# An order of their own for the first two segments of a pipelined delta-rule layer

### Which function is being tuned?

```python
def step(Sm, inp):                                   # 512 tokens, one after another, 16 batches x 16 heads
    qi, ki, vi, bi = inp
    Sk = jnp.einsum('bhkv,bhk->bhv', Sm, ki)
    Sm = Sm + bi[..., None, None] * (ki[..., :, None] * (vi - Sk)[..., None, :])
    return (Sm, jnp.einsum('bhkv,bhk->bhv', Sm, qi))
...
x = rmsnorm(hidden_states, ln1)                      # (16, 512, 128), dk = 8
q = l2norm(silu(x @ Wq).reshape(B, S, H, dk))
k = l2norm(silu(x @ Wk).reshape(B, S, H, dk))
v = silu(x @ Wv).reshape(B, S, H, dk)
beta = sigmoid(x @ Wb)
o = delta_rule(q, k, v, beta).reshape(B, S, D)
h = hidden_states + o @ Wo
y = rmsnorm(h, ln2)
h = h + silu(y @ Wg) * (y @ Wu) @ Wd                 # attention layer's output
...
w1 = layernorm(hidden_states + h)
out = layernorm(w1 + fp8_linear(w1))                 # quantised 128 x 128 linear with a bias
```

### What does the change do?

The loop starts at s = 0, and what the iterations -4 to -1 did is written out in `first_segments` on each engine. In it each tensor of segments 0 and 1 has its own store, issued as soon as it is there, and its own load; half of the first x is loaded from ScalarE's queue; ScalarE runs one Silu on one element ahead of everything; k's weights are loaded before q's. The rows and the solve of segment 0, and the copy of u, run on VectorE instead of GpSimd (and ScalarE); GpSimd scales q of segment 0 after that. The one semaphore for stores and the one for loads become three each (q, k, v; beta; head sums). The later iterations use the same store and load functions: there, too, a tensor waits for its own producer, the head sums are loaded first, and VectorE's normalisation waits for the head sums alone.

```diff
+        def prepare(eng, tt, n, par, normed):
+
+            wuv, kbv = wu_rows[par], kb_rows[par]
+            eng.wait_ge(raw_in, (n + 1) * LANE_DMAS)
+            eng.wait_ge(norm_ok, normed)
+            wait(eng, scan_ok, done(n - 1) * SEG_OPS)
+            wait(eng, u_ok, done(n - 1))
+            scaled(tt, wuv, 1, rs_qk[:, 1]).then_inc(rows_ok, 1)
+            eng.wait_ge(beta_in, (n + 1) * LANE_DMAS)
+            eng.wait_ge(rows_ok, n * 3 + 1)
+            tt(kbv[:], wuv[:, :, :, 0:DK], per_token(beta[:]), ALU.mult).then_inc(rows_ok, 1)
+            eng.wait_ge(rows_ok, n * 3 + 2)
+            wait(eng, pair_ok, n)
+            wc = wuv[:].rearrange("p (c i) s e -> p c i s e", i=C)
+            kc = kbv[:].rearrange("p (c i) s e -> p c i s e", i=C)
+            for j in range(C - 1):
+                rows = pair_prod[:, :, PAIR_ROW[j]:PAIR_ROW[j + 1], :]
+                tt(rows.rearrange("p c (i s) e -> p c i s e", s=SL), wc[:, :, j + 1:C, :, 0:DK],
+                   kc[:, :, j:j + 1].broadcast_to([P, NCH, C - 1 - j, SL, DK]), ALU.mult).then_inc(pprod_ok, 1)
...
+        def solve(eng, tt, n, par):
+
+            wc = wu_rows[par][:].rearrange("p (c i) s e -> p c i s e", i=C)
+            eng.wait_ge(pair_ok, n + 1)
+            eng.wait_ge(v_ok, n + 1)
+            for j in range(C - 1):
+                shape = [P, NCH, C - 1 - j, SL, 2 * DK]
+                coef = pair[:, :, PAIR_ROW[j]:PAIR_ROW[j + 1]].rearrange("p c (i s) -> p c i s", s=SL)
+                tmp = solve_tmp[:, :, 0:C - 1 - j]
+                wait(eng, solve_ok, n * SOLVE_OPS + 2 * j)
+                tt(tmp, coef.unsqueeze(4).broadcast_to(shape), wc[:, :, j:j + 1].broadcast_to(shape),
+                   ALU.mult).then_inc(solve_ok, 1)
+                eng.wait_ge(solve_ok, n * SOLVE_OPS + 2 * j + 1)
+                tt(wc[:, :, j + 1:C], wc[:, :, j + 1:C], tmp, ALU.subtract).then_inc(solve_ok, 1)
...
-        qkv_loads = [(ln1c[:], ln1.rearrange("(p a) -> p a", a=1)), (wq[:], Wq), (wk[:], Wk), (wv[:], Wv), (wb[:], Wb)]
+        qkv_loads = [(ln1c[:], ln1.rearrange("(p a) -> p a", a=1)), (wk[:], Wk), (wq[:], Wq), (wv[:], Wv), (wb[:], Wb)]
...
+            def store_projection(n, i):
+
+                sp.wait_ge(qkv_ok, n * 5 + i + 1)
+                wait(sp, raw_in, n * LANE_DMAS)
+                which = (1, 0, 2)[i]
+                sp.dma_start(d_qkv[which].rearrange("b h d t -> (h d) b t"),
+                             qkvT[:, which, :].rearrange("p (b t) -> p b t", b=NB)).then_inc(qkv_out, 16)
+
+            def store_beta(n):
+                sp.wait_ge(qkv_ok, n * 5 + 5)
+                wait(sp, beta_in, n * LANE_DMAS)
+                sp.dma_start(d_stat[0].rearrange("b h t -> h b t"),
+                             betaT[:].rearrange("p (b t) -> p b t", b=NB)).then_inc(beta_out, 16)
+
+            def store_head_sums(n):
+                sp.wait_ge(ssT_ok, n + 1)
+                wait(sp, sums_in, n * LANE_DMAS)
+                for i in range(2):
+                    row = P // 2 + i * 2 * H
+                    sp.dma_start(d_stat[1 + i].rearrange("b h t -> h b t"),
+                                 ssT[row:row + H, :].rearrange("p (b t) -> p b t", b=NB)).then_inc(sums_out, 16)
+
+            def load_head_sums(n, begun):
+                sp.wait_ge(sums_out, (n + 1) * 32)
+                wait(sp, norm_ok, begun)
+                for sl in range(SL):
+                    lanes = slice(sl * LB, (sl + 1) * LB)
+                    sp.dma_start(sumsq[:, 0:QK].rearrange("p (n s t) -> p n s t", n=2, s=SL)[:, :, sl, :],
+                                 d_stat[1:3, lanes].rearrange("n b h t -> (b h) n t")).then_inc(sums_in, 16)
+
+            def load_raw(n):
+                sp.wait_ge(qkv_out, (n + 1) * 48)
+                wait(sp, rows_ok, n * 3)
+                wait(sp, v_ok, n)
+                for sl in range(SL):
+                    lanes = slice(sl * LB, (sl + 1) * LB)
+                    sp.dma_start(raw[:, :, sl, :, :].rearrange("p n d t -> p n (d t)"),
+                                 d_qkv[:, lanes].rearrange("n b h d t -> (b h) n (d t)")).then_inc(raw_in, 16)
+
+            def load_beta(n):
+                sp.wait_ge(beta_out, (n + 1) * 16)
+                wait(sp, rows_ok, n * 3)
+                for sl in range(SL):
+                    lanes = slice(sl * LB, (sl + 1) * LB)
+                    sp.dma_start(beta[:, sl, :], d_stat[0, lanes].rearrange("b h t -> (b h) t")).then_inc(beta_in, 16)
...
             def body(s, par, pair_of, has):
                 if has(4):
-                    wait(sp, xn_ok, done(s + 3))
-                    load_x(xa[par], (s + 4) * T, x_in[par])
+                    wait(sp, xn_ok, s + 3)
+                    load_x(sp, xa[par], s + 4, range(R), x_in[par])
                 if has(-1):
                     load_residual(s - 1)
                     sums_to_tokens(s - 1)
                 if has(2):
-                    sp.wait_ge(qkv_ok, (s + 3) * 5)
-                    wait(sp, raw_in, (s + 2) * LANE_DMAS)
-                    for n in range(3):
-                        sp.dma_start(d_qkv[n].rearrange("b h d t -> (h d) b t"),
-                                     qkvT[:, n, :].rearrange("p (b t) -> p b t", b=NB)).then_inc(qkv_out, 16)
-                    sp.dma_start(d_stat[0].rearrange("b h t -> h b t"),
-                                 betaT[:].rearrange("p (b t) -> p b t", b=NB)).then_inc(qkv_out, 16)
-                if has(2):
-                    sp.wait_ge(ssT_ok, s + 3)
-                    wait(sp, raw_in, (s + 2) * LANE_DMAS)
-                    for n in range(2):
-                        row = P // 2 + n * 2 * H
-                        sp.dma_start(d_stat[1 + n].rearrange("b h t -> h b t"),
-                                     ssT[row:row + H, :].rearrange("p (b t) -> p b t", b=NB)).then_inc(qkv_out, 16)
-                if has(2):
-                    sp.wait_ge(qkv_out, (s + 3) * OUT_DMAS)
-                    wait(sp, rows_ok, done(s + 2) * 3)
-                    wait(sp, v_ok, done(s + 2))
-                    wait(sp, norm_ok, norm_begun(s))
-                    for sl in range(SL):
-                        lanes = slice(sl * LB, (sl + 1) * LB)
-                        sp.dma_start(sumsq[:, 0:QK].rearrange("p (n s t) -> p n s t", n=2, s=SL)[:, :, sl, :],
-                                     d_stat[1:3, lanes].rearrange("n b h t -> (b h) n t")).then_inc(raw_in, 16)
-                        sp.dma_start(beta[:, sl, :],
-                                     d_stat[0, lanes].rearrange("b h t -> (b h) t")).then_inc(raw_in, 16)
-                        sp.dma_start(raw[:, :, sl, :, :].rearrange("p n d t -> p n (d t)"),
-                                     d_qkv[:, lanes].rearrange("n b h d t -> (b h) n (d t)")).then_inc(raw_in, 16)
+                    for i in range(3):
+                        store_projection(s + 2, i)
+                    store_beta(s + 2)
+                    store_head_sums(s + 2)
+                    load_head_sums(s + 2, norm_begun(s))
+                    load_raw(s + 2)
+                    load_beta(s + 2)
...
-            every_iteration(sp, body, {FIRST + 1: lambda: load(qkv_loads, qkv_w_in),
-                                       FIRST + 2: lambda: load(loads, w_in)})
+            def first_segments():
+                load_x(sp, xa[0], 0, range(R // 2), x_in[0])
+                load(qkv_loads, qkv_w_in)
+                load_x(sp, xa[1], 1, range(R), x_in[1])
+                load(loads, w_in)
+                sp.wait_ge(xn_ok, 1)
+                load_x(sp, xa[0], 2, range(R), x_in[0])
+                store_projection(0, 0)
+                store_projection(0, 1)
+                store_head_sums(0)
+                store_projection(0, 2)
+                store_beta(0)
+                load_head_sums(0, 0)
+                load_raw(0)
+                load_beta(0)
+                sp.wait_ge(xn_ok, 2)
+                load_x(sp, xa[1], 3, range(R), x_in[1])
+                store_projection(1, 0)
+                store_projection(1, 1)
+                store_projection(1, 2)
+                store_beta(1)
+                store_head_sums(1)
+                load_head_sums(1, norm_begun("first"))
+                load_raw(1)
+                load_beta(1)
+
+            first_segments()
+            every_iteration(sp, body)
...
+            def first_segments():
+                for n in range(2):
+                    transpose_xn(n, 0)
+                    for i in range(3):
+                        project(n, i)
+                    sum_heads(n)
+                    project(n, 3)
+                    if n == 0:
+                        transpose_w8()
+                transpose_xn(2, 0)
+
+            first_segments()
+            every_iteration(pe, body, {1: lambda: pe.wait_ge(w_scaled, 9)})
...
+            load_x(sc, xa[0], 0, range(R // 2, R), x_in[0])
             sc.wait_ge(init_ok, 3)
...
+            def negate_v(n):
+
```

(188 more changed lines are left out.)

### What does the profiler show before the change?

One profiled execution on the slowest core, in us unless ns is written; L12 is line 12 of the kernel. 1 busy time (PEld: TensorE's weight loads), 2 busy tenths in 40 slices (PEclk: granted clock), 3 DMA queues, 4 the chain that ended last, 5 costly groups with the idle time before them and its releaser, 6 DMA issues.

```text
span 637.1 us, 8918 instructions
## 1 busy us (share of the span) xinstructions
PE 489.5 (77%) x2121; PEld 304.3 (48%) x2121; DVE 538.9 (85%) x1451; ACT 414.7 (65%) x1283; POOL 472.8 (74%) x343
## 2 busy tenths in 40 slices
PE   2742454788779888888888888888889878789872
PEld 1210143555355555464555555555555454557541
DVE  3025999998899899989899999999999899987676
ACT  4544143456649788796969797979696748373573
POOL 1043768685798989798989898989898898946430
PEclk9777667799789999898999999999999889799996
DMA  4464505353533536261716262626253532021112
GB/s 124 61 124 100 116 1 91 87 90 89 89 90 66 113 59 136 52 142 28 149 37 114 67 122 74 122 74 113 65 98 81 94 86 61 7 52 32 17 34 50
DMA packets 205716, 51.07 MB, mean 80 GB/s; under 512 B 163168, under 2 KB 205408, under 8 KB 205664
## 3 DMA queue, kind: packets, MB, share of 16 engines
q1 hardware_dynamic: 205376, 50.37, 37.5%
q10 hardware_dynamic: 288, 0.13, 0.1%
HBM read 27.93 MB, written 22.54 MB: 79 GB/s over the span
## 4 chain that ended last, share of the span: by engine, by line
PE 39%; POOL 25%; DVE 17%; issue 10%; ACT 5%; SPq 1%; DMA 1%; POOLq 0%; ACTq 0%; DVEq 0%
PE ps_p L420 16%; POOL qs_prod L299 9%; POOL wu_rows L1066 7%; POOL solve_tmp L1063 7%; DVE states L1341 4%; PE ps_z L539 4%; PE ps_g L436 3%; DVE ws_prod L1325 3%; DVE outer_bank L1332 3%; PE ps_g L437 3%; PE ps_x L436 2%; DVE scan_bank L1330 2%; PE ps_p L437 2%; PE ps_h L539 2%; PE ps_g L397 2%
## 5 line engine op out<-in xcount | busy, mean ns | idle before, releaser
L420 PE MATMUL ps_p<-qs_prod,ident 128*128 128x256 f32 x496 | 125.0, 410 | 40.5 <-POOL qs_prod L299 39.2
L1341 DVE TENSOR_TENSOR states<-states,outer_bank 128x128 f32<-128x128 f32 x512 | 145.5, 284 | 11.1
L299 POOL TENSOR_TENSOR qs_prod<-states,qn_rows 128x2048 f32<-128x2048 f32 (+1 forms) x32 | 145.2, 4543 | 1.9 <-DVE states L1341 1.4
L420 PEld LDWEIGHTS ps_p<-qs_prod,ident 128*128 128x128 f32 x496 | 100.7, 206 | 74.6 <-POOL qs_prod L299 51.3
L1330 DVE TENSOR_REDUCE scan_bank<-ws_prod 128x64 f32<-128x576 f32 x128 | 97.1, 759 | 3.2
L1325 DVE TENSOR_TENSOR ws_prod<-scan_bank,states 128x512 f32<-128x512 f32 x128 | 88.4, 690 | 4.9
L1332 DVE TENSOR_TENSOR outer_bank<-scan_bank,kb_rows 128x512 f32<-128x512 f32 x128 | 89.0, 695 | 2.4
L1031 POOL TENSOR_TENSOR wu_rows<-raw,rs 128x512 f32<-128x512 f32 x16 | 23.2, 1451 | 83.0 <-DVE rs L1202 57.7
L1066 POOL TENSOR_TENSOR wu_rows<-wu_rows,solve_tmp 128x768 f32<-128x768 f32 (+2 forms) x48 | 61.0, 1271 | 3.8
L1088 POOL TENSOR_TENSOR act<-pool_gate,pool_up 128x512 f32<-128x512 f32 x30 | 38.3, 1276 | 27.5 <-ACT pool_up L721 21.4
L1063 POOL TENSOR_TENSOR solve_tmp<-pair,wu_rows 128x768 f32<-128x768 f32 (+2 forms) x48 | 51.5, 1072 | 7.2 <-DVE pair L1350 4.7
(11 more groups left out here) (190 smaller groups left out, 1156.6 us busy)
## 6 DMA issues: line engine op xcount, KB each, us to landing
d_qkv<-qkvT SPq DMA_DIRECT2D x48, 256.0 KB, 4.7
raw<-d_qkv SPq DMA_DIRECT2D x32, 384.0 KB, 3.9
xa<-in_L_attn_hidden_states SPq DMA_DIRECT2D x64, 64.0 KB, 2.8
xr<-in_L_attn_hidden_states SPq DMA_DIRECT2D x64, 64.0 KB, 2.2
d_o<-o_lane SPq DMA_DIRECT2D x16, 256.0 KB, 2.1
oT<-d_o SPq DMA_DIRECT2D x16, 256.0 KB, 3.4
out<-yout SPq DMA_DIRECT2D x60, 64.0 KB, 2.7
d_stat<-ssT SPq DMA_DIRECT2D x32, 32.0 KB, 1.9
```

The lines of the kernel that those rows point to most:

```text
L299: return tensor_tensor(qs_prod[half][:, :, cols].rearrange("p k (t s v) -> p t s v k", s=SL, v=DK), states[:, t0:t0 + count].rearrange("p ...
L420: last = mm(ps_o, ident[:], qs_prod[half][:, k, :], start=(k == 0), stop=(k == DK - 1))
L1341: V.tensor_tensor(states[:, t0 + i, :], states[:, (t0 + i - 1) % T, :], outer[:, i, :], ALU.subtract).then_inc(scan_ok, 1)
```

### What were the times without the change?

| | |
|---|---|
| time, median of 3 runs | 634.0 us (632.57 to 634.13) |
| the profiled execution | 638.79 us, span 637.1 us |
| VectorE (DVE) busy | 538.9 us, 85% |
| TensorE (PE) busy | 489.5 us, 77% |
| GpSimd (POOL) busy | 472.8 us, 74% |
| ScalarE (ACT) busy | 414.7 us, 65% |
| granted TensorE clock, mean | 0.916 |

### What did the forecast say?

VectorE's scan was taken to set the end, so an earlier first scan counts in full. The terms summed to 16.7 us; about 1 us for the second step's wait left 16, or 618 us, range 611 to 625.

### What happened to the run time?

New time over old: 0.9658, so faster.

The changed kernel takes 613.95 us (median of 4 runs, 609.41 to 615.43) against 634.07 us before (4 runs, 632.57 to 635.91): 20.1 us less by the medians, ratio 0.9658 with a 95% interval of 0.9621 to 0.9694, which on 634 us is 21.7 us (19.4 to 24.0).

What follows compares the result with a forecast made beforehand.

Steps and rivals of the forecast that it cites:

- the end is set by VectorE's scan: VectorE's segment-after-segment scan from 54.99 us: starting it earlier moves the end by as much, if the second segment's data keep up.
- copy of u: Copy of u into ws_prod, just ahead of the first scan: 0.4 us gained.
- Stores and loads, "about 5 us": Ahead of the first scan: k and q stored as they come, leaving v's store and the reload behind the projections.
- normalisation, 3.7: Normalisation ahead of the first rows, ending at 40.24: moves under the load of raw, 3.7 us gained.
- v's store and the reload: All that was expected to remain behind the first projections once k and q are stored early; about 5 us gained.
- The wait of the second step, 1 us given back: Second segment's head sums, stored only after raw has landed, may hold the first scan's second step by about 1 us.
- The loop, named only as a danger: Later segments' new store and load order: 1.4 us lost on VectorE in each of 14 would give about 637 us.
- Rows and solve on VectorE: First segment's rows and solve moved from GpSimd, less the scaled q: 13.6 us become about 7.5, 6 us gained.
- waiting for the negated v: First solve: negated v stands behind the second segment's projections on ScalarE; 1.5 us given back.
- The start of x: First squares of x at 3.6 instead of 5.47, gaining 1.9 us; scaled x no longer behind second segment's squares, 1.2 us.

### Why was the prediction right, and where its terms were off?

**The main cause.** VectorE scans the 16 segments one after another, and before the change it waited for a segment's rows only ahead of the first. The change lets it start at 36.98 us instead of 54.99, and the end moves with it: 18.0 of the 20.1 us measured. Two runs show that the start passes on to the end. With the first segment's rows and solve back on GpSimd the scan started 4.35 us later and the kernel took 5.4 us more (by the ratios, on 634 us, with about 4 us of doubt to either side). With the first two segments' stores and loads put back the scan lost 15.1 us (10.6 at its start, 4.56 in a wait of its second step), the kernel took 14.2 us more with the same doubt, and the profiled span grew by 14.8 us while VectorE's wait for ScalarE's gate (the Silu of y @ Wg) stayed as it was (11.0 and 10.9 us).

The forecast's "the end is set by VectorE's scan" says more than these runs do. VectorE is busy for 478.8 of the 509.1 us of the scan after the change, but TensorE is busy for 414.7 of them and GpSimd for 434.1, and the chain that ended last passes through TensorE for 38% of the span and through VectorE for 25%. Shown is that a later start of the scan moves the end by as much, not that VectorE alone holds it.

About 2 us are left for the loop. With the new order of stores and loads in the loop alone, on the old start, the kernel took 0.36% less (0.02 to 0.7%), or 2.3 us; with the old order put back in the loop of the changed kernel it took 1.3 us more, which is inside the noise. No run put back the earlier start of x or the copy of u by itself; their share is read from the two profiles.

**The forecast was 618 us, a gain of 16; measured were 613.95.** The mechanism was right: an earlier first scan moves the end by as much. The four stages of the start, cut at the ends of the first transposed x and the starts of the rows and of the copy of u, show the sizes:

| stage | before | after | gain | forecast |
|---|---|---|---|---|
| up to the first transposed x | 0 to 13.36 | 0 to 10.52 | 2.8 | 3.1 |
| projections, stores, loads, normalisation | 13.36 to 40.24 | 10.52 to 26.79 | 10.6 | 8.7 |
| rows, pair sums, solve | 40.24 to 53.84 | 26.79 to 36.31 | 4.1 | 4.5 |
| copy of u | 53.84 to 54.99 | 36.31 to 36.98 | 0.5 | 0.4 |

- *Stores and loads, "about 5 us", and normalisation, 3.7 (3.8 by the lines it was read from).* This was the term that was too small, by 1.9 us. The step that failed was the picture of what stays behind the projections: "v's store and the reload" of raw. After the change raw is not on the path at all. The head sums (the sums of squares by which q and k are normalised) were stored at 17.84, ahead of v, and loaded from 20.19; the normalisation started on them at 23.05 and ended at 26.7, and by then raw had landed. The rows now start on the small transfer and the 3.7 us behind it, not on the large one; the solve in turn starts on the negated v that ScalarE writes for it, behind the second segment's projections.
- *The wait of the second step, 1 us given back.* It did not come: in the changed kernel the first segment takes 30.42 us from scan to scan, before 30.41. It was no idle worry, though: with the stores and loads of the first two segments in the old order that wait is 4.56 us. Which part of the new order keeps it away, the first segment's or the second's, no run separates.
- *The loop, named only as a danger.* The forecast saw the new order in the later segments as the way to lose. It brought 2.3 us (0.1 to 4.4). VectorE's normalisation had waited for raw in two segments of the scan (1.69 and 1.37 us in the profile) and now needs the head sums alone; with only the loop changed these waits were gone and the scan took 514.1 us instead of 517.2. The profile before showed these waits, 12.6 us in 3 waits with a longest of 9.5, and only that one was ahead of the scan. Reading that line would have given the 3.1 us.
- *Rows and solve on VectorE.* 13.6 us became 9.5: 8.3 of work, forecast as 7.5, and 1.2 of waiting for the negated v, forecast as 1.5. The rate was mixed: k's rows, read across raw with tokens and channels exchanged, took 1.05 us on VectorE and not the 0.69 of the product that the forecast had taken as its measure.
- *The start of x.* Of the 2.8 us, 1.7 are the squares' earlier start (5.47 to 3.78): ScalarE could begin on the data 0.4 us earlier with two queues (at 3.78, not 4.18), and the 1.28 us of the table load fell under the transfer. The other 1.2 are the second segment's squares, no longer ahead of the scaled x.

**What the profiled pair overstates.** The spans differ by 26.2 us, the medians by 20.1. The scan in the profile after is 8.1 us shorter; 3.1 of that are the waits for raw. Another 3.1 are waits for the gate, which differ from execution to execution (next but one section), and 1.7 come from one VectorE instruction that was slow less often (same section); neither is shown to come from the change.

### What carries over to other kernels?

When one engine runs a long serial scan almost without waits, the time ahead of its first step counts in full, and the start of the pipeline deserves an order of its own: the loop's waits are set for a pipeline that is full. Split a wait for "all stores" or "all loads" by what each consumer needs; here a small transfer fed the long dependent chain, and the large one then hid behind it. Add up all the waits of a kind and not the longest alone: the shorter ones may lie in the loop. An engine that is idle until the loop fills can take the first segment's work of a slower one.

### What did the runs show of the hardware?

**TensorE's clock fell in some segments and not in others, for the same instructions.** Windows of the kernel before, one around the start of a gate stage in segment 7 (counted from 0) and one in segment 8, each with the stretch ahead of it in which TensorE does little (from:to, length, busy and count of PE, PEld, DVE, ACT, POOL, then the granted clock, DMA share, GB/s):

```profile
296.00:298.00 2.00, 0.63 (x4) 0.42 (x4) 1.90 (x4) 1.83 (x6) 1.92 (x2) 1.00 0.00 0
298.00:300.00 2.00, 1.93 (x3) 0.90 (x4) 1.86 (x7) 1.92 (x6) 1.92 (x4) 0.55 0.26 93
...
330.00:332.30 2.30, 0.68 (x5) 0.42 (x4) 2.16 (x5) 2.13 (x7) 2.22 (x2) 1.00 0.01 4
```

```profile
332.30:335.00 2.70, 2.65 (x6) 1.25 (x7) 2.53 (x8) 2.53 (x8) 2.62 (x5) 1.00 0.28 97
```

In both, TensorE was busy for 0.6 to 0.7 us of about 2; then the clock fell to its lower level (1.2 GHz; 0.55 over the window) in the first and stayed at the upper (2.4 GHz; 1.00) in the second. The first product of the stage with its pair, from the timeline, slow and fast:

```profile
298.07 1.97 PE L436 MATMUL ps_g<-yT,wg 128*128 128x512 f32 x2 [0.69 <-ACT yT L753]
```

```profile
332.36 1.12 PE L436 MATMUL ps_g<-yT,wg 128*128 128x512 f32 x2 [0.69 <-ACT yT L753]
```

ScalarE's gate then comes later, and VectorE, which needs it for its own product, waits 1.90 us instead of 0.19: a segment takes 34.28 us instead of 32.58. In the profile before, the waits above 1.6 us came in segments 3, 6, 7, 13 and 15, in the profile after in 10, 13 and 15. At 1.7 us each, a few such segments more or less would make up most of the up to 8 us between the fastest and the slowest run of one kernel here; no run held the clock to prove it. The granted clocks fit: of the six runs of the changed kernel with the loop's old order, the fastest (609.71 us) had 0.940 and the slowest (618.07 us) 0.922. The Trainium skill's page "TensorE: Matmul & The Clock Gate", section "What's actually happening", says that the number of slow matmuls at the start of a kernel varies from run to run. No run here counted those; these traces show that in one run the same stage met the lower clock in one segment and not in the next.

**Two-input products on VectorE against GpSimd.** For the same tiles in this chip's runs: k's rows 1.05 us against 1.46, beta's product 0.69 against 1.15, the three pair products 1.10 against 2.08. That is a factor of 1.4 to 1.9. The Trainium skill's "GPSIMD Engine Reference", section "Engine selection", gives about 2 for products of two inputs; here only the pair products come near it.

**One VectorE instruction took 0.42 us or 0.9 us, by what GpSimd was doing.** From the kernel before:

```profile
244.68 0.73 POOL L1066 TENSOR_TENSOR wu_rows<-wu_rows,solve_tmp 128x256 f32<-128x256 f32 x1
244.79 0.90 DVE L1242 TENSOR_SCALAR magic<-xs_round 128x512 int32<-128x512 int32 x1
```

GpSimd's instruction ended at 245.41, and VectorE's 0.28 us after it. So it was in all 20 of the slow ones in the scans of the two profiles, before and after: GpSimd's running instruction had 0.38 to 0.63 us left when VectorE's began, and VectorE's ended 0.28 us after it, 0.66 to 0.91 us after its own start. Where GpSimd's had 0.1 us or less left, or GpSimd was idle, it took 0.42 us.
